# The last mixture's coefficients: from products with a selector to transfers that repeat a row

**Profiler page.** How to read it: one execution, slowest core, us unless ns; L and a number is a source line. 1 busy time by engine, 2 the same in 40 slices (tenths; PEclk the granted TensorE clock), 3 DMA queues, 4 the chain that set the end, 5 groups by cost and what they waited for, 6 DMA issues and landing times.

```text
span 1613.6 us, 16568 instructions
## 1 busy us (share of the span) xinstructions
PE 1459.9 (90%) x5279; PEld 787.1 (49%) x5290; DVE 1202.7 (75%) x1962; ACT 888.2 (55%) x1602; POOL 372.1 (23%) x239
## 2 busy tenths in 40 slices
PE   5889999999899999988999999768887888999998
PEld 2444565586344444444555555333233333477776
DVE  7796785574566377598898988686999999656655
ACT  6455475465233033369787878577865533344443
POOL 1002332250111011000000000030589866023332
PEclk9999999999899999999999999988999999999999
DMA  4001981540400000212120213002000000111110
GB/s 137 1 1 68 345 307 58 123 62 1 157 0 0 17 0 1 80 56 56 43 65 22 79 21 103 22 1 85 0 1 1 0 1 0 56 44 50 51 45 27
DMA packets 45942, 88.18 MB, mean 55 GB/s; under 512 B 10208, under 2 KB 27552, under 8 KB 43552
## 3 DMA queue, kind: packets, MB, share of 16 engines
q1 hardware_dynamic: 40768, 61.42, 13.1%
q0 software_dynamic: 5088, 25.69, 4.5%
HBM read 70.44 MB, written 7.22 MB: 48 GB/s over the span
## 4 chain that ended last, share of the span: by engine, by line
PE 34%; DVE 9%; ACT 6%; issue 4%; POOL 4%; PEldq 0%; DMA 0%; POOLq 0%; DVEq 0%; SPq 0%; ACTq 0%; PEld 0%
PE bank L159 25%; PE bank L3288 3%; POOL s_bu L3183 3%; DVE s_bu L3003 2%; PE bank L2528 2%; PE bank L2504 1%; DVE s_bu L2998 1%; PE bank L3214 1%; DVE g_p L2175 1%; PE bank L2515 1%; DVE g_th L2194 1%; POOL q_t L2751 1%; ACT g_p L2341 0%; PE bank L2503 0%; PEldq L147 0%
## 5 line engine op out<-in xcount | busy, mean ns | idle before, releaser
L3183 POOL TENSOR_TENSOR s_bu<-s_rep,s_du 128x1024 f32<-128x1024 f32 x64 | 150.5, 2356 | 88.7 <-ACT s_rep L3051 52.7
L2998 DVE TENSOR_TENSOR_SCAN s_bu<-bank,s_bu 128x1024 f32<-128x1024 f32 x64 | 146.1, 2282 | 4.7 <-POOL s_bu L3183 2.9
L159 PE MATMUL bank<-e_xs,e_wsp 128*128 128x512 f32 x528 | 127.8, 391 | 0.7 <-issue 0.7
L3288 PE MATMUL bank<-s_bu,ident 128*128 128x512 f32 x256 | 123.0, 603 | 0.7 <-DVE s_dl L2955 0.2
L2751 POOL TENSOR_TENSOR q_t<-q_t,q_g 128x704 f32<-128x704 f32 x8 | 13.8, 1719 | 426.1 <-ACT q_t L2796 426.1
L3067 ACT ACTIVATE bank<-s_dl,s_an 128x510 f32<-128x510 f32 x128 | 82.8, 683 | 53.1 <-DVE s_bu L2998 53.1
L159 PEld LDWEIGHTS bank<-e_xs,e_wsp 128*128 128x128 f32 x528 | 99.1, 188 | 22.8 <-issue 1.9
L159 PE MATMUL bank<-r_am,r_b 128*128 128x512 f32 x240 | 106.0, 592 | 1.4 <-DVE r_am L1795 1.4
L1861 ACT ACTIVATE r_sl<-bank 128x512 f32<-128x512 f32 x28 | 16.7, 597 | 128.7 <-PE bank L159 128.7
L159 PE MATMUL bank<-conditioned,g_wqk 128*128 128x512 f32 x160 | 79.9, 625 | 8.0 <-ACT g_th L2366 7.8
L3398 DVE TENSOR_TENSOR e_s<-e_s,bank 128x512 f32<-128x512 f32 (+1 forms) x50 | 34.3, 686 | 68.8 <-ACT e_s L3530 68.8
(11 more groups left out here) (533 smaller groups left out, 3551.2 us busy)
## 6 DMA issues: line engine op xcount, KB each, us to landing
g_turn<-g_q SPq DMA_DIRECT2D x64, 128.0 KB, 2.3
e_wgu<-in_e_gu SPq DMA_DIRECT2D x22, 256.0 KB, 2.7
b_vw<-b_values SPq DMA_DIRECT2D x48, 64.0 KB, 3.4
e_wd<-in_e_down SPq DMA_DIRECT2D x22, 128.0 KB, 2.6
r_w<-in_r_w SPq DMA_DIRECT2D x3, 896.0 KB, 9.3
g_wqk<-in_g_qk SPq DMA_DIRECT2D x4, 640.0 KB, 4.2
g_wgv<-in_g_gv SPq DMA_DIRECT2D x4, 640.0 KB, 3.9
g_wo<-in_g_wo SPq DMA_DIRECT2D x4, 512.0 KB, 3.4
```

The lines of the kernel that those rows point to most:

```text
L159: last = e.matmul(out, lhs, rhs, start=start and n == 0, stop=stop and n == len(pairs) - 1, skip_group_check=True)
L2998: e.tensor_tensor_scan(b, flat(k.pairs[n % 2][:, :, :]), b, 0.0, ALU.mult, ALU.add).then_inc(k["s_scanned"].up(), 1)
L3183: e.tensor_tensor(m.bu[n % m.NBU][:, :, :], m.rep[:, 2 * np:2 * np + 2, :], m.du[:, et, half(h)].unsqueeze(1).to_broadcast([P, 2, HALF]), ...
L3288: summed = e.matmul(banks[6][:, :], k.ident[:, :], m.bu[(n - 1) % m.NBU][:, i, :], start=np == 0 and i == 0, stop=np == m.NP - 1 and i == ...
```

**Old kernel.**

| what | before |
|---|---|
| time, median of 3 runs (lowest to highest) | 1616.33 us (1613.63 to 1619.97) |
| the profiled execution: its time, its span | 1614.88 us, 1613.6 us |
| mean granted TensorE clock in it | 0.972 |
| busy, share of the span: TensorE, VectorE, ScalarE, GpSimd | 90%, 75%, 55%, 23% |
| moved by the DMA queues, mean rate | 88.18 MB, 55 GB/s |

**Task.**

```python
def _L3_ffn_ref(x, rg_w, ru_w, extra_scale, extra_bias, Wg, Wu, Wd, Sg, Su, Sd):
    H, I, E, K, ISH = 256, 176, 16, 4, 2 * 176
    B, S = (4, 256)
    ...
    xf = x.reshape(-1, H)
    w, idx = _router(xf, rg_w, ru_w, extra_scale, extra_bias)
    coeff = jnp.einsum('tk,tke->te', w, jax.nn.one_hot(idx, E, dtype=w.dtype))
    def step(y, ew):
        wg, wu, wd, c = ew
        h = jax.nn.silu(xf @ wg.T) * (xf @ wu.T)
        return (y + h @ wd.T * c[:, None], None)
    y, _ = lax.scan(step, jnp.zeros_like(xf), (Wg, Wu, Wd, coeff.T))
    z = jax.nn.silu(xf @ Sg.T) * (xf @ Su.T) @ Sd.T
    return (y + z).reshape(shape)
```

**Patch.** The selector products, the copies that follow them, the split of the rows into three parts and the selector's loads and casts go. The 16 rows of coefficients are stored to memory once, as float32, and for each block one or two transfers read the row of an expert and write it to each of that expert's partitions in a tile of 128 x 1024 float32; there are three such tiles. SyncE issues the weights of block q + 1 ahead of the coefficients of block q. TensorE's gate waits for the product of two units before, as the shared units did; VectorE's multiplication waits for the transfers of its block.

```diff
--- before.py
+++ after.py
@@ -3332,6 +3332,7 @@
     SI = 2 * I
     SHARED = 3 * NH
     UNITS = SHARED + Q * NH
+    NC = 3
 
     def __init__(self, k):
         k.at(k.selective.end)
@@ -3339,21 +3340,29 @@
         self.wr, self.srow, self.revi = b("e_wr", [P, CT, 2 * E]), b("e_row", [P, 2, E]), b("e_revi", [P, TT, E])
         self.sg, self.sd = b("e_sg", [P, CT, 2 * self.SI]), b("e_sd", [P, 3, C])
         k.at(k.low)
-        self.rows, self.rows3 = b("e_rows", [E, TOK]), b("e_rows3", [96, TOK], BF16)
+        self.rows = b("e_rows", [E, TOK])
+        self.kept = k.nc.dram_tensor("e_coefficients", [E, TOK], F32).ap()
         self.lg = b("e_lg", [P, TT, 2 * E])
         self.pr, self.bi, self.hot, self.tk = [b(n, [P, TT, E]) for n in ("e_pr", "e_bi", "e_hot", "e_tk")]
-        self.tmp, self.st, self.middle = b("e_tmp", [P, 2, TT, 16]), b("e_st", [P, TT]), b("e_middle", [E, TOK], BF16)
+        self.tmp, self.st = b("e_tmp", [P, 2, TT, 16]), b("e_st", [P, TT])
         self.wgu, self.wd = [b(f"e_wgu{j}", [P, CT, 2, P]) for j in range(4)], [b(f"e_wd{j}", [P, C]) for j in range(4)]
         self.wsp = [[b(f"e_wsp{j}{i}", [P, CT, 2, P], F32R) for i in range(2)] for j in range(2)]
         self.wdsp = [[b(f"e_wdsp{j}{i}", [P, C], F32R) for i in range(2)] for j in range(4)]
         self.xs = [b(f"e_xs{i}", [P, CT, TOK], F32R) for i in range(2)]
-        self.sel, self.selb = [b(f"e_sel{j}", [96, P]) for j in range(4)], [b(f"e_selb{j}", [96, P], BF16) for j in range(2)]
-        self.cf = [b(f"e_cf{j}", [P, HALF]) for j in range(4)]
+        self.cf = [b(f"e_cf{j}", [P, TOK]) for j in range(self.NC)]
         self.s = [b(f"e_s{i}", [P, HALF]) for i in range(4)]
         self.h = [[b(f"e_h{i}{j}", [P, HALF], F32R) for j in range(2)] for i in range(4)]
 
     def shared_rows(self, n):
         return min(P, self.SI - (n // NH) * P)
+
+    def experts(self, q):
+
+        first, cut = q * P // self.I, (q * P // self.I + 1) * self.I - q * P
+        return [(first, 0, min(cut, P))] + ([(first + 1, cut, P)] if cut < P else [])
+
+    def coefficients_loaded(self, q):
+        return 16 * sum(len(self.experts(x)) for x in range(q % self.NC, q + 1, self.NC))
 
 
 def top4_ahead_sync(k, e):
@@ -3368,26 +3377,33 @@
 
 def top4_sync(k, e):
     m, d = k.top4, k.d
-    for q in range(m.Q):
+
+    def weights(q):
         j = q % 4
         if q >= 4:
-            e.wait_ge(*k["e_picked"].at(q - 3))
             e.wait_ge(*k["e_weights_low"].at(2 * (q - 4) + 2))
         e.dma_start(m.wgu[j][:, :, :, :], d["e_gu"][q // 2, q % 2]).then_inc(k[f"load_e_weights{j}"].up(16), 16)
         e.dma_start(m.wd[j][:, :], d["e_down"][q // 2, q % 2]).then_inc(k[f"load_e_weights{j}"].up(16), 16)
-        e.dma_start(m.sel[j][:, :], d["e_sel"][q // 2, q % 2]).then_inc(k[f"load_e_weights{j}"].up(16), 16)
+
+    def coefficients(q):
+        j = q % m.NC
+        if q >= m.NC:
+            e.wait_ge(*k["e_masked"].at(2 * (q - m.NC) + 2))
+        for x, a, b in m.experts(q):
+            e.dma_start(m.cf[j][a:b, :], m.kept[x:x + 1, :].partition_broadcast(b - a)).then_inc(k[f"load_e_cf{j}"].up(16), 16)
+    for q in range(m.NC + 1):
+        weights(q)
+    e.wait_ge(*k["e_rows_out"].at(NH))
+    e.dma_start(m.kept, m.rows[:, :]).then_inc(k["store_e_rows"].up(16), 16)
+    e.wait_ge(*k["store_e_rows"].at(16))
+    for q in range(m.Q):
+        if m.NC < q + 1 < m.Q:
+            weights(q + 1)
+        coefficients(q)
 
 
 def top4_loaded(k, e, q):
-    e.wait_ge(*k[f"load_e_weights{q % 4}"].at(48 * (q // 4 + 1)))
-
-
-def top4_pick(k, e, q):
-    m = k.top4
-    top4_loaded(k, e, q)
-    if q >= 2:
-        e.wait_ge(*k["e_spread"].at(2 * (q - 2) + 2))
-    e.tensor_copy(m.selb[q % 2][:, :], m.sel[q % 4][:, :]).then_inc(k["e_picked"].up(), 1)
+    e.wait_ge(*k[f"load_e_weights{q % 4}"].at(32 * (q // 4 + 1)))
 
 
 def top4_product(k, e, n):
@@ -3445,19 +3461,6 @@
     for h in range(NH):
         e.wait_ge(*k["e_rows_turned"].at(h + 1))
         e.tensor_copy(r[:, half(h)], banks[2 + h][0:E, :]).then_inc(k["e_rows_out"].up(), 1)
-    e.wait_ge(*k["e_rows_out"].at(NH))
-    e.wait_ge(*k["e_zeroed"].at(1))
-    e.tensor_copy(m.rows3[0:E, :], r).then_inc(k.v_steps.sem, 1)
-    settled()
-    e.tensor_tensor(r, r, m.rows3[0:E, :], ALU.subtract).then_inc(k.v_steps.sem, 1)
-    settled()
-    e.tensor_copy(m.middle[:, :], r).then_inc(k.v_steps.sem, 1)
-    settled()
-    e.tensor_copy(m.rows3[32:32 + E, :], m.middle[:, :])
-    e.tensor_tensor(r, r, m.middle[:, :], ALU.subtract).then_inc(k.v_steps.sem, 1)
-    settled()
-    e.tensor_copy(m.rows3[64:64 + E, :], r).then_inc(k["e_rows_ready"].up(), 1)
-    top4_pick(k, e, 0)
     for n in range(m.K - 1, m.UNITS + 1):
         x = n - 1 - m.SHARED
         if x >= 0:
@@ -3469,10 +3472,9 @@
             if n >= m.SHARED:
                 x = n - m.SHARED
                 e.wait_ge(*k["e_product"].at(n + 1))
-                e.wait_ge(*k["e_spread_out"].at(x + 1))
-                e.tensor_tensor(s, s, m.cf[x % 4][:, :], ALU.mult).then_inc(k["e_masked"].up(), 1)
-                if x % 2 == 0 and x // 2 + 1 < m.Q:
-                    top4_pick(k, e, x // 2 + 1)
+                q = x // 2
+                e.wait_ge(*k[f"load_e_cf{q % m.NC}"].at(m.coefficients_loaded(q)))
+                e.tensor_tensor(s, s, m.cf[q % m.NC][:, half(x % 2)], ALU.mult).then_inc(k["e_masked"].up(), 1)
     for h in range(NH):
         e.wait_ge(*k["e_down"].at(m.UNITS - 1 + h))
         for c in range(CT):
@@ -3503,14 +3505,6 @@
     e.wait_ge(*k["e_shifted"].at(1))
     e.activation(pr, pr, ACT.Exp).then_inc(k["e_exp"].up(), 1)
     top4_split(k, e, 0)
-
-    def spread_out(n):
-        x = n - m.SHARED
-        if 0 <= x < m.UNITS - m.SHARED:
-            e.wait_ge(*k["e_spread"].at(x + 1))
-            if x >= 4:
-                e.wait_ge(*k["e_masked"].at(x - 3))
-            e.copy(m.cf[x % 4][:, :], banks[4 + 2 * (n % 2)][:, :]).then_inc(k["e_spread_out"].up(), 1)
     for n in range(m.UNITS + 1):
         x = n - 1 - m.SHARED
         if x >= 0:
@@ -3528,14 +3522,12 @@
                 else:
                     e.wait_ge(*k["e_hidden_low"].at(o - m.SHARED + 1))
             e.activation(m.s[n % 4][0:rows, :], banks[4 + 2 * (n % 2)][0:rows, :], ACT.Silu).then_inc(k["e_gate"].up(), 1)
-            spread_out(n + 1)
             if n >= m.SHARED and n % 2 == 0 and n + 2 < m.UNITS:
                 top4_split(k, e, (n - m.SHARED) // 2 + 1)
 
 
 def top4_pool(k, e):
     m = k.top4
-    e.memset(m.rows3[:, :], 0.0).then_inc(k["e_zeroed"].up(), 1)
     for q in range(m.Q):
         e.wait_ge(*k["e_weights_high"].at(2 * q + 1))
         e.tensor_tensor(m.wsp[q % 2][1][:, :, :, :], m.wgu[q % 4][:, :, :, :], m.wsp[q % 2][0][:, :, :, :], ALU.subtract).then_inc(k["e_weights_low"].up(), 1)
@@ -3548,21 +3540,12 @@
     e.wait_ge(*k["load_e_router"].at(48))
     token_logits_tensor(k, e, 7, m.wr, 2 * m.E, banks[1], k["e_logits"])
     e.wait_ge(*k["load_e_shared"].at(32))
-
-    def spread(n):
-        x = n - m.SHARED
-        if 0 <= x < m.UNITS - m.SHARED:
-            if x == 0:
-                e.wait_ge(*k["e_rows_ready"].at(1))
-            e.wait_ge(*k["e_picked"].at(x // 2 + 1))
-            e.wait_ge(*k["e_product"].at(n - 1))
-            mm(e, banks[4 + 2 * (n % 2)][:, :], [(m.selb[x // 2 % 2][:, :], m.rows3[:, half(x % 2)])]).then_inc(k["e_spread"].up(), 1)
     for n in range(m.UNITS + 2):
         if n < m.UNITS:
             gate, up, h = banks[4 + 2 * (n % 2)], banks[5 + 2 * (n % 2)], n % 2
+            if n >= 2:
+                e.wait_ge(*k["e_product"].at(n - 1))
             if n < m.SHARED:
-                if n >= 2:
-                    e.wait_ge(*k["e_product"].at(n - 1))
                 f, rows, x = (n // 2) * P, m.shared_rows(n), [k.XC[:, c, half(h)] for c in range(CT)]
                 mm(e, gate[0:rows, :], [(m.sg[:, c, f:f + rows], x[c]) for c in range(CT)])
                 mm(e, up[0:rows, :], [(m.sg[:, c, m.SI + f:m.SI + f + rows], x[c]) for c in range(CT)]).then_inc(k["e_up"].up(), 1)
@@ -3570,13 +3553,10 @@
                 q = (n - m.SHARED) // 2
                 if n == m.SHARED:
                     e.wait_ge(*k["e_x_low"].at(2))
-                e.wait_ge(*k["e_spread_out"].at(n - m.SHARED + 1))
                 e.wait_ge(*k["e_weights_low"].at(2 * q + 1))
                 w, x = m.wsp[q % 2], [[p[:, c, half(h)] for p in m.xs] for c in range(CT)]
                 mm(e, gate[:, :], split_pairs([[p[:, c, 0, :] for p in w] for c in range(CT)], x))
                 mm(e, up[:, :], split_pairs([[p[:, c, 1, :] for p in w] for c in range(CT)], x)).then_inc(k["e_up"].up(), 1)
-            if n >= m.SHARED:
-                spread(n + 1)
         if n == 3:
             e.wait_ge(*k["e_coefficients"].at(1))
             for tt in range(TT):
@@ -3601,8 +3581,6 @@
                     pairs = split_pairs([[p[:, tile(c)] for p in m.wdsp[x // 2 % 4]]], [[p[:, :] for p in m.h[x % 4]]])
```

(7 more changed lines are left out.)

**Effect.** Faster: a run takes 0.9% less time than it did.

| what | before | after |
|---|---|---|
| time, median of 5 runs (lowest to highest) | 1616.33 us (1613.63 to 1619.97) | 1601.82 us (1599.69 to 1606.77) |
| the profiled execution: its time, its span | 1614.88 us, 1613.6 us | 1599.69 us, 1598.1 us |

The ratio of the times is 0.991, with a 95% interval of 0.9885 to 0.9936: the change makes the kernel faster, by 10 to 19 us.

What follows compares the result with a forecast made beforehand. The prediction took TensorE's own work to bound the last stage: 11.2 us from 43 products plus 1.1 us for the first, less about 1 us for new waits, saves 11.3 us, giving 1605.0 us, range 1600.5 to 1609.0 us.

Steps and rivals of the forecast that it cites:

- What bounds the stage: Last stage, from 1411 us on: TensorE, busy for all of 170.00 us between 1420 and 1590, is the limit.
- The price of a product: In each unit on TensorE: a coefficient product costs 0.26 us, not its row's 0.39; 43 of them give 11.2 us.
- The copies: ScalarE's copies in the last stage: they lie beside TensorE's work and give nothing by themselves.
- The transfers: One store and 22 loads of 512 KB added: loads issued some 16 us before use, so TensorE should see neither.
- The way to the other side: Loads land late, TensorE waits 1 us in each of 22 blocks: about 1627 us; slower had a chance of 0.04.
- The sum: Whole last stage: 11.2 us in the units plus 1.1 ahead, 12.3 us, less about 1 us: 11.3 us saved.
- the first product and its copy: Ahead of the first gate: TensorE's start at 1411.92 to the gate at 1413.03, after the copy, 1.1 us saved.
- new waits: Small waits that the change might add: about 1 us taken off the 12.3 us gain.

**Why the prediction was right, and where a step of it was not.**

**The cause.** The time fell from 1616.33 to 1601.82 us because TensorE, busy without a gap in the last mixture, no longer makes a coefficient product in each of 44 units. From the first gate to the last the 43 units fell from 187.17 to 176.66 us, 0.244 us each; with only the products put back into the changed kernel they took 187.30 us and the kernel 1613.88 us, though nothing used what they made. The whole gain needed ScalarE's copies out of the next gate's way as well: with the products alone taken out, 7.08 of the 10.51 us came.

**What bounds the stage.** The prediction took TensorE for the limit on its busy share of 100% in the middle of the stage. TensorE was the limit, as the products put back show, but the busy share doesn't show it. It is 160.00 of 160.00 us at a granted clock of 1.00 after the change, and the same with the products taken out and the copies kept, where each unit waits for a copy and takes 4.17 us instead of 4.07 or 4.08. The rows of products overlap (0.39 us long, 0.227 us apart), so a wait of 0.1 us leaves no gap between them.

**The price of a product.** It was forecast at 0.26 us, from the time between two gates less the neighbours' slots (the slot is the distance from one start to the next), and not at the 0.39 us that the product's own row shows. Measured: 0.244 us with the change, 0.247 us when put back. By the row, 43 products would have been 16.8 us; they were 10.5. A row gives how long one product is under way, and the next starts before it ends: twelve gate and up products take 2.72 us, 0.227 us each, while their rows have a mean of 0.39 us. The Trainium skill's page "TensorE: Matmul & The Clock Gate", in "Single matmul latency", gives (398 + N) / 2.4 ns for one bf16 product alone, an estimate of 379 ns at N = 512. The same page of the Trainium skill says under "Part 2: What happens when you issue a matmul" that the drain of one product overlaps the next, so that a stream of them comes every 216 ns or so. The trace agrees with the first, with 0.38 to 0.39 us for the row of a coefficient product, and comes near the second, with a spacing of 0.227 us for the gate and up products.

**The copies: the step that failed.** The prediction said that ScalarE's copies lie beside TensorE's work and give nothing by themselves. The second half is so: with the products kept and the copies gone, the units stayed at 187.30 us, and only the first copy, which stands alone ahead of the first gate, gave 1.07 us. But they did not lie wholly beside it. With the products taken out and the copies kept, the units took 180.09 us, and 39 weight loads waited 0.23 us each for a copy; with the copies moved ahead of the silu, 176.66 us. So 3.4 of the 10.5 us came only because the copies went too: with the copies left behind the silu a product was worth 0.165 us (7.08 over 43) and not 0.244. The price of a product, read from the slots, holds only when the next thing in line is out of the way. In this the sum was lucky: in the units it priced the products alone, and came out because the change removed both.

**The transfers.** The store of the coefficient rows and the loads that repeat them were forecast to stay unseen, with 16 us of lead for a load. A load in mid-stage is issued 19.7 us before its use; the loads land in 3.9 us at the median and 8.2 at most. They are 36 and not 22, since most blocks have rows of two experts. The first five go out from 1398.94 to 1401.15 us and are first used at 1413.66. TensorE waits for none of them: its units take 176.66 us, as in the kernel without products that makes its copies early and has no such loads. The way to the other side, loads that come late in each block, did not happen.

**The sum.** The forecast was 11.2 us in the units and 1.1 for the first product and its copy, 12.3 us, less about 1 for new waits: 11.3, against 14.5 between the medians. In the profiles TensorE's stretch gave 12.0 us: 10.5 in the units, where a product cost 0.244 us and not 0.26, and 1.5 ahead of them. The new waits, about 1 us, are the term that was most off: there are none. Of the 15.5 us between the two profiled spans another 0.9 lie behind the last gate and 2.6 ahead of the stage, in code that is the same. Neither is shown to be the change's. Behind the last gate TensorE's last products start 6.40 us later in both kernels; the stores of the output landed in 3.7 us before and 3.1 after. Ahead of the stage the two profiles drift apart in steps of both signs: the kernel after was 1.35 us late at 65 us, 1.39 us early at 436 us and 3.42 us early at 765 us. Five profiles, with the same code there, begin the stage anywhere between 1371.94 and 1375.02 us. Why was not settled.

**What to carry to other kernels.**

Price a product on a busy TensorE by the distance between starts, not by the duration on its row; here 0.25 us against 0.39. Before counting a removed instruction as a gain, ask what the next one waits for besides it: a copy that ended 0.3 us ahead of the next gate showed as 0.5 us in the waits of before, and would have kept a third of the gain. A busy share of 100% doesn't answer that question, since overlapping rows hide a short wait; putting the removed work back alone, and taking it out alone, does. Repeating a row over partitions is work that transfers can do, here at a busy share of a third in place of 0.15, if the tile count lets them be issued well ahead: three tiles gave 19.7 us for loads of 4.

**What the runs showed of the hardware.**

VectorE's multiplication by the coefficients takes 0.69 us alone. After the change it starts 0.17 us behind GpSimd's subtraction of 1.29 us (1471.55 and 1471.38) in the first unit of a block, and takes 1.66 to 1.67 us there: it moves as if it began only when that one was nearly done. This holds for 21 of the 22 blocks; in the last, where GpSimd has no weights left to split, it takes 0.69 us. In the kernel before the multiplication starts first and keeps its 0.69 us; the subtraction takes 1.53 us, and the selector's cast behind it 1.32 us instead of 0.22:

```profile
1487.47 0.69 DVE L3473 TENSOR_TENSOR e_s<-e_s,e_cf 128x512 f32<-128x512 f32 x1
...
1487.79 1.53 POOL L3541 TENSOR_TENSOR e_wsp<-e_wgu,e_wsp 128x512 fp32r<-128x512 f32 x1 [5.86 <-ACT e_wsp L3487]
1488.09 1.32 DVE L3390 CAST e_selb<-e_sel 96x128 bf16<-96x128 f32 x1
```

What turned the order is the place of ScalarE's copy, not the cast. GpSimd waits for ScalarE's cast of the weights, and the copy stood between the silu and that cast. With the products out, the selector's cast kept and the copy moved ahead of the silu, the order is that of after:

```profile
1481.39 1.29 POOL L3539 TENSOR_TENSOR e_wsp<-e_wgu,e_wsp 128x512 fp32r<-128x512 f32 x1 [5.72 <-ACT e_wsp L3485]
1481.56 1.67 DVE L3471 TENSOR_TENSOR e_s<-e_s,e_cf 128x512 f32<-128x512 f32 x1
...
1483.14 0.76 DVE L3388 CAST e_selb<-e_sel 96x128 bf16<-96x128 f32 x1
```

ScalarE's wait for the multiplication follows the copy too (1415 to 1580 us): 22.5 us before, 23.5 with the products alone taken out, 62.4 with the copy early and 64.1 after, all off the path that TensorE sets. The Trainium skill's page "SBUF — State Buffer", in "SBUF: two separate sides", says that a VectorE operation with two inputs in SBUF and a GpSimd operation that reads SBUF exclude each other for a whole instruction. The trace agrees, with 1.67 us against 0.69 for the multiplication where it comes second, and 1.53 against 1.29 for the subtraction where that does.
